# Order of the coarse score tiles in a decoder of eight cores, and four scrap buffers for their maxima

## The chip, the cores and the metric

The kernel runs on all eight cores of one Trainium2 chip. The metric is the device time in microseconds (us) of the slowest core. Each core runs one program on its five engines: TensorE (PE, the matrix unit), VectorE (DVE), ScalarE (ACT), GpSimd (POOL) and SyncE (SP, which only starts transfers here). The engines run their own streams of instructions and wait for each other through semaphores.

## The reference

The input x is 2 x 1024 x 128, float32. The output is x + branch(xn) + decoder(xn) with xn = layernorm(x). The branch is a gated linear recurrence with a normalised attention behind it; the change does not touch it. The decoder has four layers:

```python
L, H, NH, NKV, HD, FF, E, K = (4, 128, 16, 4, 64, 256, 8, 2)
def _attention(x, wq, wk, wv, wo, cos, sin, causal_bias):
    q, k, v = ...                     # x @ wq, x @ wk, x @ wv, split in heads
    q = q * c + _rot_half(q) * sn
    k = k * c + _rot_half(k) * sn
    ...                               # 4 query heads share one key head
    scores = jnp.einsum('bhqd,bhkd->bhqk', q, k) / jnp.sqrt(HD)
    scores = scores + causal_bias
    attn = jax.nn.softmax(scores, axis=-1)
    out = jnp.einsum('bhqk,bhkd->bhqd', attn, v)
    return out @ wo
...
for l in range(L):
    x = jnp.clip(x + _attention(_rms(x, ln1_w[l]), ...), -100.0, 100.0)
    x = jnp.clip(x + _moe(_rms(x, ln2_w[l]), ...), -100.0, 100.0)
```

`_moe` is a mixture of 8 experts of which each token takes the 2 with the largest router probability. The softmax needs the maximum of each query's scores over the keys that it may see; how these maxima are found is what the change is about.

## The kernel before

**Division.** Cores 0 to 3 hold batch element 0, cores 4 to 7 element 1. Each core computes layers 0 to 2 in full for its 1024 tokens (`layer_block`), and the last layer only for its own 256 tokens (`last_block`, with its own table of work; the change leaves it alone). So the cores do nearly the same work, with no exchange between layers.

**Pairs and steps.** The attention of a layer is cut into 16 pairs. A pair is two query heads, one in each row half of the contraction (64 rows each), times one half of the queries (512). Pairs 0 to 7 belong to the first half of the queries, 8 to 15 to the second half. A step is a tile of 128 keys (the last step of a pair does two): pairs 0 to 7 have 3 steps each, pairs 8 to 15 have 7, so a layer has 80 steps, 0 to 79. In a step PE computes the scores of both heads (`score`, L1101, into the pair of PSUM banks 0 and 1), ACT takes the exponential (`exponentials`, L1029), POOL masks diagonal tiles (L946), DVE and POOL add up the probabilities of one head each (L830 and L958), and two steps later PE multiplies the probabilities with the values (`mix`, L1121, bank 2). The score of a step can start only after the exponential of the step before has emptied banks 0 and 1.

**Units beside the steps.** All other work of the attention is cut into units that stand between the score and the mix of a step: norm, key, query and value projections, output pieces, router, the coarse scores, the maxima made of them, and others. `wanted` says when each is due, `schedule` places them, at most two in a step of the second half and three in one of the first. So each engine has a fixed order of instructions. The units share PSUM banks 3 to 7; `layer_banks` gives a unit the banks that were used least recently, one for most kinds, two for a coarse unit. A query projection is followed by a chain for the rotary embedding: SP swaps halves by a transfer, DVE multiplies with the cosines (`cosines`, L452), POOL with the sines and adds (`sines`, L459 and L462), ACT and DVE split the result in a high and a low part (`high` L478, `low` L490).

**Coarse units.** To know each query's maximum before the exponentials, PE computes the scores once more with the queries on the partitions (L716, high parts only). A coarse unit is one tile of 128 queries of a pair, for both heads, against up to 512 keys. A pair of the second half has eight: for each of its four query tiles qb (0 to 3) a unit of part 0, in which the keys are the 512 of the first half (called a first-half unit below), and one of part 1, in which they are the keys of the second half up to and with the diagonal tile, (qb + 1) x 128 columns (a diagonal unit). A pair of the first half has only the four diagonal units. DVE reduces a first-half unit to `earlier` (L508, one reduction for each head) and a diagonal unit to `maxima` (L510, a custom instruction that adds the causal mask, takes the maximum, and starts from `earlier`; its elementwise output goes to a scrap tensor, `unused`). When a pair's eight units are done, the maxima unit transposes the maxima, ACT negates them into `maxrow`, and SP copies them into `shift_row`, which the pair's score matmuls add in.

The eight units of a pair stand in a fixed row, called places 1 to 8 below. The coarse units of pairs 8 to 15 run ahead of the pairs themselves, in steps 17 to 68. Places 1 and 2 of pair 8 stand in step 17, 3 to 5 in step 18, 6 to 8 in step 19. The seven steps for the others are: pair 9 in 20 to 26, pair 10 in 27 to 33, pair 11 in 33 to 40, pair 12 in 41 to 47, pair 13 in 48 to 54, pair 14 in 55 to 61, pair 15 in 62 to 68; mostly one unit in a step, and places 7 and 8 (6 and 7 in pair 10) share one. The second unit of these steps is a query projection (steps 21, 28, 35, 42, 49, 56), the values (23), output pieces (29 to 32), the maxima and so on. `Picks` (L532 on) puts the choice of the experts on DVE around steps 57 to 60.

**What PE waits for.** Each matmul of a unit waits until its bank is read (`released`, called in `tensor_unit`). For a bank that a coarse unit had, this is DVE's count `s_max`, which rises by one with each L508 or L510. In the other direction DVE waits for `s_unit`. In `vector_unit`, L510 also waits until `s_max` has reached `done - 2`, twice the ordinal of the unit less 2, that is, until DVE's own work on the unit before the last one is over, because the two scrap tensors are written in turn.

Of the kernel before, what the change touches and what calls it, by code (L numbers as in the profile page):

```python
# [10 lines left out]
BF16 = mybir.dt.bfloat16  # L11
# [110 lines left out]
def coarse_units(h):  # L122

    qc = pair_of(h)[0]
    return [("coarse", h, qb, part) for qb in range(4) for part in range(1 - qc, 2)]


def coarse_keys(unit):
# [364 lines left out]
def vector_unit(dve, m, plan, n):  # L493

    unit = plan.units[n]
    kind = unit[0]
    if kind == "coarse":
        h, qb, part = unit[1:4]
        qc, done = pair_of(h)[0], 2 * plan.ordinal("coarse", n)
        dve.wait_ge(m.s_unit, n + 1)  # L500
        if qb == 0 and part == 1 and plan.count(("maxima", h - 2)):
            dve.wait_ge(m.s_maxrow, plan.count(("maxima", h - 2)))
        if part == 1 and done > 2:
            dve.wait_ge(m.s_max, done - 2)
        for i in range(2):
            bank, keys = m.bank[plan.banks[n][i]], coarse_keys(unit)
            if part == 0:
                dve.reduce_max(m.earlier[:, i, qb:qb + 1], bank[:, 0:HALF], AX.X).then_inc(m.s_max, 1)  # L508
            else:
                dve.tensor_tensor_reduce(out=m.unused[i][:, 0:keys], in0=bank[:, 0:keys], in1=m.causal[:, HALF - keys:HALF],  # L510
                                         scale=1.0, scalar=m.earlier[:, i, qb:qb + 1] if qc else -3e38, op0=ALU.add,
                                         op1=ALU.max, accum_out=m.maxima[h % 2][:, i, qb:qb + 1]).then_inc(m.s_max, 1)
    elif kind == "output" and unit[2] == OUTPUT_PIECES - 1:

        bq = unit[1]
        dve.wait_ge(m.s_unit, n + 1)
        a = m.x[:, bq, :, :]
        dve.tensor_tensor(a, m.bank[plan.banks[n][0]][:, :].rearrange("p (t c) -> p t c", c=C), a, ALU.add).then_inc(m.s_sum, 1)
        dve.wait_ge(m.s_sum, 2 * bq + 1)
        dve.tensor_scalar(a, a, -LIMIT, LIMIT, ALU.max, ALU.min).then_inc(m.s_sum, 1)  # L520
# [1248 lines left out]
def decoder_tensors(m):  # L1769
# [39 lines left out]
    m.square = m.sb("square", [P, HT, C])  # L1809
    m.maxima = [m.sb(f"maxima{i}", [P, 2, 4]) for i in range(2)]  # L1810
    m.earlier = m.sb("earlier", [P, 2, 4])
    m.unused = [m.sb(f"unused{i}", [P, HALF], BF16) for i in range(2)]
    m.maxrow = [m.sb(f"maxrow{i}", [8, P], F32R) for i in range(2)]
    m.stat = m.sb("stat", [P, 3, HALVES, HT])
    m.wq, m.wk, m.wv = m.sb("wq", [C, NH // 2, P]), m.sb("wk", [C, NKV // 2, P]), m.sb("wv", [C, NKV * HD])
# [885 lines left out]
```

## Time and profile before

| | |
|---|---|
| median of 3 runs | 1393.84 us (1393.41 to 1400.15) |
| profiled execution, its own time | 1391.62 us |
| its span on the slowest core (core 4) | 1389.9 us |
| spans of the eight cores | 1379.9 to 1389.9 us |
| mean granted clock of TensorE, by core | 0.954 to 0.960 |
| PE busy | 1236.8 us, 89% of the span |
| DVE busy | 944.2 us, 68% |
| POOL busy | 706.4 us, 51% |
| ACT busy | 633.1 us, 46% |

The profile comes from one execution, on the slowest core. Busy time is time in which an engine computes; waiting, branching and starting transfers don't count. The granted clock is the share of TensorE's full 2.4 GHz that the chip allowed; 0.5 is its lower level of 1.2 GHz. Engines are named PE, PEld (PE's loading of weights), DVE, ACT, POOL and SP; L716 is line 716 of the kernel. In a row, `out<-in` names the tensors, and what stands after `<-` in brackets is idle time of that engine ahead of the instruction and what ended it. Layer 0 starts step 0 at 133.9 us, layer 1 at 510.9 and layer 2 at 885.6.

### The profile page before, as it was taken

Reading aid. Unit: us, or ns where it says so; the run is one execution under the profiler, and the core shown is the slowest. Engines: PE = TensorE matmul, PEld = TensorE weight load, DVE = VectorE, ACT = ScalarE, POOL = GpSimd, SP = SyncE. Lnnn points to the kernel's source line nnn. Section 1 sums busy time; section 2 is a strip of 40 time slices with the busy share of each in tenths; the row PEclk is TensorE's granted clock in tenths of the full one; section 3 lists DMA queues with packets and bytes.
Section 4 is the critical chain, followed back from the end, with each engine's and each line's share of the span. In section 5 each row is a group of like instructions: output and inputs, shape, how many; then the busy total and the mean of one; then the engine's idle time right before and its main releaser. Section 6 shows DMA issues by size and latency. Waiting matters only on the chain. (4 is left out here: it accounts for less than half of the span.)

```text
span 1389.9 us, 22785 instructions; the slowest of 8 cores (1379.9 to 1389.9 us)
## 1 busy us (share of the span) xinstructions
PE 1236.8 (89%) x7758; PEld 739.0 (53%) x7758; DVE 944.2 (68%) x2046; ACT 633.1 (46%) x890; POOL 706.4 (51%) x732
## 2 busy tenths in 40 slices
PE   6997889998989979899999889889999898976886
PEld 3444445544468654454444677545544457863446
DVE  6966666699637576758985366767689844647864
ACT  5486545454534435444544343355455444223332
POOL 1022675576743537765756435375576653414551
PEclk9999989999999999999999999999999999977898
DMA  5012200000002321000000022210000001213001
GB/s 130 2 46 63 56 23 13 20 17 9 24 13 79 91 72 40 9 16 17 16 9 24 23 80 80 77 31 17 9 24 9 9 24 46 80 42 106 9 1 50
DMA packets 56962, 52.37 MB, mean 38 GB/s; under 512 B 10992, under 2 KB 45968, under 8 KB 56848
## 3 DMA queue, kind: packets, MB, share of 16 engines
q1 hardware_dynamic: 56848, 50.91, 13.5%
q8 instruction: 64, 1.05, 0.3%
q14 instruction: 50, 0.41, 0.1%
HBM read 32.58 MB, written 0.13 MB: 24 GB/s over the span
## 5 line engine op out<-in xcount | busy, mean ns | idle before, releaser
L1029 ACT ACTIVATE probs<-banks 128x768 f32<-128x768 f32 (+1 forms) x192 | 186.2, 970 | 212.5 <-PE banks L1101 198.3
L830 DVE TENSOR_TENSOR prob_sum<-prob_sum,probs 128x384 f32<-128x384 f32 (+1 forms) x192 | 194.5, 1013 | 61.9 <-POOL probs L946 42.0
L958 POOL TENSOR_TENSOR prob_sum<-prob_sum,probs 128x384 f32<-128x384 f32 (+1 forms) x192 | 223.7, 1165 | 5.1 <-POOL prob_sum L958 4.9
L1121 PE MATMUL banks<-probs,values 128*64 128x512 f32 (+3 forms) x960 | 190.6, 495 | 0.0
L508 DVE TENSOR_REDUCE earlier<-banks 128x1 f32<-128x512 f32 x192 | 123.2, 682 | 63.5 <-PE banks L716 63.4
L965 POOL TENSOR_TENSOR mixed<-mixed,recip 128x512 f32<-128x512 f32 x48 | 62.8, 1308 | 174.1 <-ACT recip L613 174.1
L716 PE MATMUL banks<-kh,qh 64*128 64x512 f32 (+3 forms) x576 | 124.8, 394 | 27.1 <-DVE maxima L510 17.8
L1101 PE MATMUL banks<-qh,kh 64*128 64x512 f32 (+2 forms) x576 | 115.0, 413 | 34.4 <-ACT probs L1029 22.8
L459 POOL TENSOR_TENSOR swapped<-swapped,sin 128x512 f32<-128x512 f32 x64 | 89.5, 1399 | 87.6 <-DMA swapped<-raw 63.1
L946 POOL TENSOR_SCALAR_AFFINE_SELECT probs<-probs 128x256 f32<-128x256 f32 x168 | 89.5, 546 | 86.5 <-ACT probs L1029 83.1
L510 DVE CUSTOM_DVE_ANT_0 unused<-banks,causal 128x128 bf16<-128x128 f32 (+1 forms) x192 | 86.2, 485 | 66.6 <-PE banks L716 63.6
L1101 PEld LDWEIGHTS banks<-qh,kh 64*128 64x128 f32 x576 | 54.0, 187 | 134.5 <-issue 58.8
L874 DVE TENSOR_TENSOR probs<-banks,prob_sum 128x1024 f32<-128x1024 f32 x48 | 58.7, 1223 | 92.5 <-ACT prob_sum L1054 67.3
L716 PEld LDWEIGHTS banks<-kh,qh 64*128 64x128 f32 x576 | 61.8, 188 | 103.3 <-issue 60.1
L510 DVE CUSTOM_DVE_ANT_0 unused<-banks,causal,earlier 128x128 bf16<-128x128 f32 (+1 forms) x192 | 97.4, 543 | 25.3 <-PE banks L716 23.5
L1054 ACT ACTIVATE prob_sum<-banks 128x1024 f32<-128x1024 f32 x48 | 49.2, 1026 | 120.7 <-PE banks L1141 120.6
L1174 PE MATMUL banks<-wd,probs 128*128 128x128 f32 x768 | 94.8, 276 | 8.7 <-DVE x L882 8.7
L462 POOL TENSOR_TENSOR rotated<-rotated,swapped 128x512 f32<-128x512 f32 x68 | 94.7, 1392 | 14.9 <-DVE rotated L452 10.1
L1174 PEld LDWEIGHTS banks<-wd,probs 128*128 128x128 f32 x768 | 92.2, 192 | 17.5 <-issue 14.8
L1101 PE MATMUL banks<-shift_row,one 64*128 64x512 f32 (+2 forms) x576 | 97.4, 351 | 0.0
L1101 PE MATMUL banks<-ql,kh 64*128 64x512 f32 (+2 forms) x576 | 97.1, 350 | 0.0
L1101 PE MATMUL banks<-qh,kl 64*128 64x512 f32 (+2 forms) x576 | 96.7, 350 | 0.0
(278 smaller groups left out, 2431.4 us busy)
## 6 DMA issues: line engine op xcount, KB each, us to landing
swapped<-raw SPq DMA_DIRECT2D x272, 64.0 KB, 2.0
wgu<-in_wg_dram SPq DMA_DIRECT2D x56, 128.0 KB, 2.1
wgu<-in_wu_dram SPq DMA_DIRECT2D x56, 128.0 KB, 2.3
wd<-in_wd_dram SPq DMA_DIRECT2D x56, 128.0 KB, 2.3
wq<-in_wq_pairs_dram SPq DMA_DIRECT2D x4, 512.0 KB, 3.4
wo<-in_wo_pairs_dram SPq DMA_DIRECT2D x4, 512.0 KB, 4.0
shift_row<-maxrow SPq DMA_DIRECT2D x104, 2.0 KB
mixed<-in_x_dram SPq DMA_DIRECT2D x2, 256.0 KB, 3.8
```

The costliest lines, as they stand in the source:

```text
L459: pool.tensor_tensor(to, to, rope_tables(m, plan.ropes[r])[1], ALU.mult).then_inc(m.s_sin, 1)
L462: pool.tensor_tensor(m.rotated[r % ROPES][:, :], m.rotated[r % ROPES][:, :], to, ALU.add).then_inc(m.s_rotated, 1)
L508: dve.reduce_max(m.earlier[:, i, qb:qb + 1], bank[:, 0:HALF], AX.X).then_inc(m.s_max, 1)
L510: dve.tensor_tensor_reduce(out=m.unused[i][:, 0:keys], in0=bank[:, 0:keys], in1=m.causal[:, HALF - keys:HALF], scale=1.0, scalar=m.earlier ...
L716: mm = pe.matmul(m.bank[plan.banks[n][i]][:, 0:keys], m.qh[q_slot(h)][rows, qb * P:(qb + 1) * P], m.kh[k_slot(kh)][gp][rows, 0:keys], star ...
L830: dve.tensor_tensor(to, to, m.probs[s % PROBS][:, 0, column:column + HALF - q0], ALU.add).then_inc(m.s_add_v, 1)
L946: pool.affine_select(out=part, in_=part, compare_op=ALU.is_ge, fill=0.0, base=0, pattern=[[0, 2], [1, P]], channel_multiplier=-1).then_inc ...
L958: pool.tensor_tensor(to, to, m.probs[s % PROBS][:, 1, column:column + HALF - q0], ALU.add).then_inc(m.s_add_p, 1)
L1029: act.activation(to[:, :, q0:HALF], scores.rearrange("p (i q) -> p i q", i=2)[:, :, q0:HALF], ACT.Exp, scale=1.0 / math.sqrt(HD)).then_inc ...
L1101: mm = pe.matmul(scores[:, i * HALF + column:i * HALF + column + HALF - q0], stationary[rows, keys], moving[rows, q0:HALF], start=(x == 0 ...
L1121: mm = pe.matmul(heads[i * HD:(i + 1) * HD, q0:HALF], m.values[k_slot(kh)][:, (kt + x) % 4, g * HD:(g + 1) * HD], probs[:, i, column:colum ...
L1174: mm = pe.matmul(m.down_bank[:, tt * C:(tt + 1) * C], m.act_in[i % 2][:, f * HALF + tt * P:f * HALF + (tt + 1) * P], m.wd[:, i % WRING, f, ...
```

## The change

The list of a pair's coarse units is built with the two loops exchanged: first the first-half units of all four query tiles, then the four diagonal ones. In columns per head the eight places were 512, 128, 512, 256, 512, 384, 512, 512 and are 512, 512, 512, 512, 128, 256, 384, 512. For pairs of the first half the list has only part 1 and stays as it is. The scrap output has four tensors instead of two, used by two units in turn, so the wait of L510 for DVE's own earlier work is for `done - 4` instead of `done - 2`. As `earlier` holds one value for each query tile and is now read by the diagonal units at the pair's end, the first first-half unit of a pair gets a wait for the last diagonal unit of the pair before.

```diff
--- before.py
+++ after.py
@@ -122,7 +122,7 @@
 def coarse_units(h):
 
     qc = pair_of(h)[0]
-    return [("coarse", h, qb, part) for qb in range(4) for part in range(1 - qc, 2)]
+    return [("coarse", h, qb, part) for part in range(1 - qc, 2) for qb in range(4)]
 
 
 def coarse_keys(unit):
@@ -498,16 +498,21 @@
         h, qb, part = unit[1:4]
         qc, done = pair_of(h)[0], 2 * plan.ordinal("coarse", n)
         dve.wait_ge(m.s_unit, n + 1)
+        if qb == 0 and part == 0 and ("coarse", h - 1, 3, 1) in plan.place:
+
+            dve.wait_ge(m.s_max, 2 * plan.count(("coarse", h - 1, 3, 1)))
         if qb == 0 and part == 1 and plan.count(("maxima", h - 2)):
             dve.wait_ge(m.s_maxrow, plan.count(("maxima", h - 2)))
-        if part == 1 and done > 2:
-            dve.wait_ge(m.s_max, done - 2)
+        if part == 1 and done > 4:
+
+            dve.wait_ge(m.s_max, done - 4)
         for i in range(2):
+            unused = m.unused[plan.ordinal("coarse", n) % 2 * 2 + i]
             bank, keys = m.bank[plan.banks[n][i]], coarse_keys(unit)
             if part == 0:
                 dve.reduce_max(m.earlier[:, i, qb:qb + 1], bank[:, 0:HALF], AX.X).then_inc(m.s_max, 1)
             else:
-                dve.tensor_tensor_reduce(out=m.unused[i][:, 0:keys], in0=bank[:, 0:keys], in1=m.causal[:, HALF - keys:HALF],
+                dve.tensor_tensor_reduce(out=unused[:, 0:keys], in0=bank[:, 0:keys], in1=m.causal[:, HALF - keys:HALF],
                                          scale=1.0, scalar=m.earlier[:, i, qb:qb + 1] if qc else -3e38, op0=ALU.add,
                                          op1=ALU.max, accum_out=m.maxima[h % 2][:, i, qb:qb + 1]).then_inc(m.s_max, 1)
     elif kind == "output" and unit[2] == OUTPUT_PIECES - 1:
@@ -1809,7 +1814,7 @@
     m.square = m.sb("square", [P, HT, C])
     m.maxima = [m.sb(f"maxima{i}", [P, 2, 4]) for i in range(2)]
     m.earlier = m.sb("earlier", [P, 2, 4])
-    m.unused = [m.sb(f"unused{i}", [P, HALF], BF16) for i in range(2)]
+    m.unused = [m.sb(f"unused{i}", [P, HALF], BF16) for i in range(4)]
     m.maxrow = [m.sb(f"maxrow{i}", [8, P], F32R) for i in range(2)]
     m.stat = m.sb("stat", [P, 3, HALVES, HT])
     m.wq, m.wk, m.wv = m.sb("wq", [C, NH // 2, P]), m.sb("wk", [C, NKV // 2, P]), m.sb("wv", [C, NKV * HD])
```

The planner gives each place the same step and the same banks as before, so the number of rows of every engine is the same, ACT, POOL and SP keep their order, and on PE and DVE only what stands at places 2 to 7 differs. Lines behind 510 move by 5 in the changed kernel (L716 is L721 there, L1101 is L1106, L1121 is L1126); L508 is L513 and L510 is L515.

PE in layer 0, place 2 of pair 14 in step 56, behind the four score terms, ahead of attention times values (L1121), the query projection (L695) and the next score; before:

```order
923 L716 MATMUL banks<-kh_11,qh_2 128x128 [waits max,high]
924 L716 MATMUL banks<-kh_11,qh_2 128x128 [waits logden]
925 L1121 MATMUL banks<-probs4,values0 64x512 [waits probs]
926 L1121 MATMUL banks<-probs4,values0 64x512
927 L695 MATMUL banks<-hT,wq 128x512 [waits hT,max]
928 L1101 MATMUL banks<-qh_0,kh_11 128x384 [waits probs]
```

and in the changed kernel:

```order
923 L721 MATMUL banks<-kh_01,qh_2 128x512 [waits max,high]
924 L721 MATMUL banks<-kh_01,qh_2 128x512 [waits logden]
925 L1126 MATMUL banks<-probs4,values0 64x512 [waits probs]
926 L1126 MATMUL banks<-probs4,values0 64x512
927 L700 MATMUL banks<-hT,wq 128x512 [waits hT,max]
928 L1106 MATMUL banks<-qh_0,kh_11 128x384 [waits probs]
```

The unit at place 2 goes from the 128 columns of the diagonal tile to the 512 of the first half's keys, and the rows around it stay.

PE in layer 0, step 61, where places 7 and 8 of pair 14 stand around a mix; before:

```order
971 L716 MATMUL banks<-kh_01,qh_2 128x512 [waits max,high]
972 L716 MATMUL banks<-kh_01,qh_2 128x512 [waits max]
973 L1121 MATMUL banks<-prob_sum1,values0 64x512 [waits taken,probs]
974 L1121 MATMUL banks<-prob_sum1,values0 64x512
975 L716 MATMUL banks<-kh_11,qh_2 128x512 [waits max,high]
976 L716 MATMUL banks<-kh_11,qh_2 128x512 [waits max]
```

and in the changed kernel:

```order
971 L721 MATMUL banks<-kh_11,qh_2 128x384 [waits max,high]
972 L721 MATMUL banks<-kh_11,qh_2 128x384 [waits max]
973 L1126 MATMUL banks<-prob_sum1,values0 64x512 [waits taken,probs]
974 L1126 MATMUL banks<-prob_sum1,values0 64x512
975 L721 MATMUL banks<-kh_11,qh_2 128x512 [waits max,high]
976 L721 MATMUL banks<-kh_11,qh_2 128x512 [waits max]
```

Place 7 has 384 columns instead of 512 and is a diagonal unit now; place 8 keeps its 512.

DVE in layer 0, steps 58 and 59, with places 4 and 5 of pair 14 around the cosines of the next query (L452) and the additions of probabilities (L830); before:

```order
497 L830 TENSOR_TENSOR prob_sum0<-prob_sum0,probs1 128x512 [waits pv,add_v,masked,pick]
498 L510 ISA unused0,maxima0<-banks,causal,earlier 128x256 [waits max,unit]
499 L510 ISA maxima0 128x1
500 L510 ISA unused1,maxima0<-banks,causal,earlier 128x256
501 L510 ISA maxima0 128x1
502 L452 TENSOR_TENSOR rotated1<-raw1,cos 128x512 [waits low,raw]
503 L830 TENSOR_TENSOR prob_sum0<-prob_sum0,probs2 128x384 [waits add_v,pv,masked]
504 L508 TENSOR_REDUCE earlier<-banks 128x1 [waits unit]
505 L508 TENSOR_REDUCE earlier<-banks 128x1
```

and in the changed kernel:

```order
495 L835 TENSOR_TENSOR prob_sum0<-prob_sum0,probs1 128x512 [waits pv,add_v,masked,pick]
496 L513 TENSOR_REDUCE earlier<-banks 128x1 [waits unit]
497 L513 TENSOR_REDUCE earlier<-banks 128x1
498 L452 TENSOR_TENSOR rotated1<-raw1,cos 128x512 [waits low,raw]
499 L835 TENSOR_TENSOR prob_sum0<-prob_sum0,probs2 128x384 [waits add_v,pv,masked]
500 L515 ISA unused2,maxima0<-banks,causal,earlier 128x128 [waits max,maxrow,unit]
501 L515 ISA maxima0 128x1
502 L515 ISA unused3,maxima0<-banks,causal,earlier 128x128
503 L515 ISA maxima0 128x1
```

Two custom instructions over 256 columns have given way to two reductions over 512 at place 4, and two reductions to custom instructions over 128 columns at place 5; the cosines stand behind place 4 as before.

DVE in layer 0, steps 60 and 61, with places 6 and 7 of pair 14 behind the last instruction of the experts' choice; before:

```order
516 L585 TENSOR_TENSOR share0<-pick,top 128x32 [waits pick]
517 L830 TENSOR_TENSOR prob_sum0<-prob_sum0,probs3 128x256 [waits pv,add_v,masked,pick]
518 L510 ISA unused0,maxima0<-banks,causal,earlier 128x384 [waits max,unit]
519 L510 ISA maxima0 128x1
520 L510 ISA unused1,maxima0<-banks,causal,earlier 128x384
521 L510 ISA maxima0 128x1
522 L508 TENSOR_REDUCE earlier<-banks 128x1 [waits unit]
523 L508 TENSOR_REDUCE earlier<-banks 128x1
```

and in the changed kernel:

```order
514 L590 TENSOR_TENSOR share0<-pick,top 128x32 [waits pick]
515 L835 TENSOR_TENSOR prob_sum0<-prob_sum0,probs3 128x256 [waits pv,add_v,masked,pick]
516 L515 ISA unused0,maxima0<-banks,causal,earlier 128x256 [waits max,unit]
517 L515 ISA maxima0 128x1
518 L515 ISA unused1,maxima0<-banks,causal,earlier 128x256
519 L515 ISA maxima0 128x1
520 L515 ISA unused2,maxima0<-banks,causal,earlier 128x384 [waits max,unit]
521 L515 ISA maxima0 128x1
522 L515 ISA unused3,maxima0<-banks,causal,earlier 128x384
523 L515 ISA maxima0 128x1
```

Place 6 goes from 384 to 256 columns, and place 7 from two reductions over 512 to custom instructions over 384.

## Rows read from the trace of the kernel before

**Rows 1.** Page, part 1: each engine's busy time, share of the span, instructions.
```profile
PE 1236.8 (89%) x7758; PEld 739.0 (53%) x7758; DVE 944.2 (68%) x2046; ACT 633.1 (46%) x890; POOL 706.4 (51%) x732
```

**Rows 2.** Stretches: from:to, length, busy PE, PEld, DVE, ACT, POOL, PEclk, DMA, GB/s.
```profile
570.40:576.00 5.60, 4.01 (x19) 1.91 (x18) 5.43 (x12) 1.45 (x3) 5.21 (x7) 0.77 0.00 1
655.80:675.10 19.30, 18.77 (x125) 9.08 (x124) 18.09 (x33) 10.48 (x15) 13.69 (x13) 1.00 0.06 15
714.40:720.40 6.00, 3.29 (x12) 1.79 (x13) 5.73 (x19) 0.57 (x1) 0.15 (x1) 0.70 0.01 3
946.00:952.00 6.00, 4.42 (x29) 1.89 (x28) 5.53 (x12) 2.77 (x5) 5.64 (x8) 1.00 0.01 2
```

**Rows 3.** Timeline of PE, steps 40 and 42: start us, length us, operation.
```profile
651.29 0.40 PE L716 MATMUL banks<-kh,qh 64*128 64x512 f32 x2
651.62 1.08 PE L1121 MATMUL banks<-prob_sum,values 128*64 128x512 f32 x4
...
659.53 0.22 PE L716 MATMUL banks<-kh,qh 64*128 64x128 f32 x2
659.68 1.08 PE L1121 MATMUL banks<-probs,values 128*64 128x512 f32 x4
660.69 0.70 PE L695 MATMUL banks<-hT,wq 128*128 128x512 f32 x1
```

**Rows 4.** Timeline of ACT, step 43; in brackets the idle time before it.
```profile
662.85 0.81 ACT L1029 ACTIVATE probs<-banks 128x768 f32<-128x768 f32 x1 [0.40 <-PE banks L1101]
```

**Rows 5.** Timeline of PE, step 61.
```profile
717.21 0.79 PE L716 MATMUL banks<-kh,qh 64*128 64x512 f32 x1 [2.71 <-DVE maxima L510]
```

**Rows 6.** Timeline of PE: step 17, behind step 37, ahead of step 41.
```profile
572.08 0.32 PE L716 MATMUL banks<-kh,qh 64*128 64x128 f32 x1 [1.59 <-DVE maxima L510]
...
644.89 0.50 PE L1101 MATMUL banks<-qh,kh 64*128 64x512 f32 x2 [0.16 <-ACT probs L1029]
...
654.48 0.50 PE L1101 MATMUL banks<-qh,kh 64*128 64x512 f32 x2 [1.35 <-ACT probs L1029]
```

**Rows 7.** Groups, PE: count, busy us, mean ns, idle before, its releasers.
```profile
L716 PE MATMUL banks<-kh,qh 64*128 64x512 f32 x288 | 73.3, 456 | 12.4 <-DVE maxima L510 12.0
...
L716 PE MATMUL banks<-kh,qh 64*128 64x128 f32 x96 | 14.4, 267 | 8.0 <-DVE maxima L510 5.4 <-ACT qh L478 2.5
```

**Rows 8.** The same view of DVE.
```profile
L508 DVE TENSOR_REDUCE earlier<-banks 128x1 f32<-128x512 f32 x192 | 123.2, 682 | 63.5 <-PE banks L716 63.4
...
L510 DVE CUSTOM_DVE_ANT_0 unused<-banks,causal,earlier 128x384 bf16<-128x384 f32 x48 | 27.5, 608 | 0.8 <-PE banks L716 0.7
...
L510 DVE CUSTOM_DVE_ANT_0 unused<-banks,causal,earlier 128x256 bf16<-128x256 f32 x48 | 21.2, 477 | 14.2 <-PE banks L716 13.7
...
L510 DVE CUSTOM_DVE_ANT_0 unused<-banks,causal,earlier 128x128 bf16<-128x128 f32 x48 | 14.8, 344 | 9.4 <-PE banks L716 8.8 <-ACT maxrow L634 0.5
```

**Rows 9.** Timeline of DVE, places 3 and 6 of pair 14.
```profile
703.46 1.29 DVE L508 TENSOR_REDUCE earlier<-banks 128x1 f32<-128x512 f32 x2 [1.19 <-PE banks L716]
...
716.54 0.61 DVE L510 CUSTOM_DVE_ANT_0 unused<-banks,causal,earlier 128x384 bf16<-128x384 f32 x1
```

**Rows 10.** Timeline of PE, step 19: places 6 and 7, the mix.
```profile
579.81 1.65 PE L716 MATMUL banks<-kh,qh 64*128 64x384 f32 x4
581.39 0.44 PE L1121 MATMUL banks<-probs,values 128*64 128x256 f32 x2
```

**Rows 11.** What line L510 waited for on DVE: idle us, times.
```profile
  DVE maxima L510: 0.7, 4
```

**Rows 12.** Timeline of DVE and POOL, step 45.
```profile
667.99 0.99 DVE L452 TENSOR_TENSOR rotated<-raw,cos 128x512 f32<-128x512 f32 x1
...
670.21 1.47 POOL L462 TENSOR_TENSOR rotated<-rotated,swapped 128x512 f32<-128x512 f32 x1
```

**Rows 13.** Timeline of DVE: two additions of 512 columns.
```profile
656.96 0.68 DVE L830 TENSOR_TENSOR prob_sum<-prob_sum,probs 128x512 f32<-128x512 f32 x1
...
664.20 1.75 DVE L830 TENSOR_TENSOR prob_sum<-prob_sum,probs 128x512 f32<-128x512 f32 x1
```

## The prediction

> **What bounds the kernel now.** I read the page's first part, then the table by stretches, then the timelines of TensorE (PE) and VectorE (DVE) step by step. The page gives PE 89% of the span and DVE 68% [rows 1], but an average over stages says little here: the coarse units of the second half run in three stretches of some 150 us, one per layer. In a regular pair of such a stretch (pair 11 into 12, 19.3 us for seven steps) PE is busy 18.77 us and DVE 18.09 us, all at the full clock of 2.4 GHz [rows 2]: both are nearly full, so the question at each place is which of them arrives last.
>
> The timeline of step 42 shows the usual case. The place-2 unit (two matmuls of 128 columns) starts at 659.53, attention x values at 659.68, the query projection at 660.69 [rows 3]. ScalarE's exponential of the next step then starts 0.40 us after ScalarE had run dry, released by PE's score [rows 4]. PE has no gap there, so whatever is added to PE in such a step lengthens the step.
>
> The other case is a DVE backlog. A coarse unit takes two of the five unit banks, so its second matmul waits for the first maximum of the unit two places back. In step 61, where DVE also picks experts, PE stands 2.71 us for DVE [rows 5], and right afterwards the clock is at its lower level of 1.2 GHz: mean granted 0.70 over 6.0 us [rows 2]. The same happens in step 17 after 1.59 us [rows 6], with 0.77 over 5.6 us in one layer and no loss (1.00) in another [rows 2]. Units waiting for DVE cost PE 12.0 us of shown idle time on 512-column matmuls and 5.4 on 128-column ones [rows 7].
>
> **The change, part by part.** The number of instructions, their sizes and the steps that hold them stay; only which unit stands at which of a pair's eight places changes, for pairs 8 to 15 of three layers. In columns per head the places held 512, 128, 512, 256, 512, 384, 512, 512; now 512, 512, 512, 512, 128, 256, 384, 512. The last layer and the pairs 0 to 7 keep their order.
>
> *PE, place 2.* 512 columns stand where 128 stood. From the start of a 512-column unit to the start of what follows it is 651.62 - 651.29 = 0.33 us, for 128 columns 659.68 - 659.53 = 0.15 [rows 3]: 0.18 us more. In pairs 9, 11, 12, 13, 14 and 15 it stands in a step in which PE has no gap (the query projection or the transposed maxima share it): 6 x 0.18 = 1.08 us a layer. In pair 10, place 2 (+0.18) and place 4 (256 to 512, about +0.12 by the same slope) are given back at places 5 and 6 (-0.18, -0.06) and 7 (-0.06), since the output projection keeps PE full in all these steps: 0. The two matmuls of a unit start within 0.01 us and use different row halves, so I count their columns once. TensorE: Matmul & The Clock Gate, section Back-to-back issue gap, in the Trainium skill states N/2.4 + 2.5 ns from one matmul to the next at full clock; by it the 384 columns are an estimated 0.16 us, and the sum would be 0.4 us lower over three layers.
>
> *PE, places 4 to 7 elsewhere.* Place 4 costs about 0.12 us in pair 9, whose step 23 also projects the values (+0.12). In the other pairs it falls into a step with 0.16 us of PE idle time that ends with the exponential [rows 6], which covers it; without this cover it would be 0.12 each in four pairs. The lighter places 5 and 6 stand in steps that the exponential bounds, so nothing comes back there. Place 7 (512 to 384) helps in two full steps, 54 and 68: -0.12 together.
>
> *DVE.* A first-half unit takes two reductions of 682 ns (1.20 us from start to start of the next work), a diagonal unit two of 344, 477 or 608 ns for 128, 256 or 384 columns [rows 8], pitches of 0.55, 0.81 and 1.07 us. Counted from the start of place 3, the new order puts DVE 0.39 us later after place 4, 0.26 us earlier after place 5 and 0.52 earlier after place 6. Place 2's extra 0.65 us vanishes where DVE waits for PE anyway: 1.19 us ahead of place 3 in pair 14 [rows 9].
>
> *Step 61, the costliest wait.* The second matmul of place 8 waits for the first maximum of place 6, which starts at 716.54 and takes 0.61, so until 717.15; PE starts at 717.21 [rows 5, 9]. After the change place 6 starts 0.26 us earlier and its first maximum is 477 ns instead of 608: 0.26 + 0.13 = 0.39 us less a layer, of 2.71. The 0.18 of place 2 shifts both engines alike. The clock still falls after what is left, 2.3 us, since it fell after 1.59.
>
> *Steps 17 to 19, pair 8.* The wait of 1.59 us is for pair 7 and stays; the matmul behind it has 512 columns now (+0.18). In step 19, places 6 and 7 start at 579.81 and the work behind them only at 581.39 [rows 10], 1.58 us for matmuls worth some 0.6: their banks wait for DVE. Places 5 and 6 are now short on DVE, so the release comes 0.1 us earlier for place 7 and 0.4 for place 8, and 384 fewer columns are in these two steps: I take -0.33. Together -0.15 us.
>
> *Buffers and waits.* The four scrap buffers remove only waits of DVE for its own last unit: 0.7 us in four cases over the whole run [rows 11], none of them on PE's way: 0. The new wait ahead of the first-half unit of a pair stands directly behind the previous pair's last unit only at the start of pair 8 and 9; it holds up DVE by about 0.15 us (0.7/4), and behind it are reductions whose banks PE does not want for over 1 us: 0. If PE wanted them, it would be 0.3 a layer.
>
> *The rotary chain.* The cosines of the next query stand behind place 4 and come up to 0.39 us later. In pair 12 they start at 667.99 and take 0.99; GpSimd's addition that needs them starts at 670.21, busy until then [rows 12]: 1.2 us of cover. In pair 14 there is none, but there the delay lies under the 2.7 us wait of step 61. Without cover it would be 0.39 in five pairs.
>
> **Sum.** 1.08 + 0.12 - 0.12 - 0.39 - 0.15 = +0.54 us a layer, +1.6 us for three. The profiled execution took 1391.62 us, 1.7 over its span; so 1393.2. The median of the runs is 2.2 above it: 1393.84 + 1.6 = 1395.4 us. About 0.5% (7 us) is what a measurement of this kernel can tell from no change, so this forecast is "same".
>
> **Rivals.**
>
> *The added columns are hidden.* If ScalarE's idle 0.40 us [rows 4] comes from something other than PE's work, the 1.08 costs nothing: 1.6 - 3.2 = -1.6, 1392.2 us. Against it: PE has no gap in these steps. Chance 0.10.
>
> *The clock stays up after step 61.* A loss of level costs (1 - 0.70)/0.5 x 6.0/2 = 1.8 us by one row and 1.3 by the other of [rows 2], say 1.55. If the shorter wait avoids it in all layers: 1.6 - 4.65 = -3.0, 1390.8 us. Against it: the step-17 wait is shorter still and mostly loses it. Chance 0.11.
>
> *Slower: the clock falls where it now holds.* Places 5 to 7 are lighter, so PE idles longer in steps 38 to 40 and 24 to 26. Ahead of step 41 it stands 1.35 us, and the clock stays up (the 19.3 us behind it run at 1.00 [rows 2]); in step 17 it stands 1.59 and falls [rows 6]. The change adds 0.05 to 0.1 to the 1.35. If this decides, at two places in three layers: 6 x 1.55 = 9.3, with 1.6 makes 1404.7 us. It decides from somewhere between 1.35 and 1.59. At one of the places: 1400. Chance 0.10.
>
> *DVE and GpSimd meet differently.* DVE's addition of 512 columns takes 1.75 us at 664.20 beside GpSimd and 0.68 at 656.96 [rows 13]. If one more addition ahead of the step-61 wait is drawn out by up to 1.07 us, it is +3.2, 1398.6; one fewer, 1392.2. SBUF — State Buffer, section Who interferes with whom, in the Trainium skill says that only a DVE instruction with two SBUF inputs blocks against GpSimd's reads, and a reduction never. By that rule the moved units, which read PSUM and at most one SBUF tensor, change nothing themselves, and only the shifted additions can. Chance 0.12, half each way.
>
> *That the change does not do what it says* is excluded: the order of instructions shows it.
>
> **How the numbers follow.** The forecast has 0.57; the five cases sum to one. Range: the hidden case and the clock case reach down to 1390.8, with the scatter of the median under it 1389; up, the meeting case and one clock place reach 1400, and the shown runs scatter to 1400.15: 1402. Beyond it lie the full clock case and tails, under 2 in 10. Faster by over 0.5% needs the hidden and the clock case at once (1.6 - 3.2 - 4.65 = -6.2) and a little more, or a backlog that held PE without a visible gap: 0.10. Slower: the slower rival and a part of the meeting case: 0.15. Same: 0.75.
>
> **What would show it.** Right: step 42 0.18 us longer with the query projection later by as much; PE's wait in step 61 at 2.3 us; the work behind place 7 in step 19 at least 0.1 us sooner; GpSimd's addition in pair 12 not waiting for the cosines. Wrong: a clock loss in steps 38 to 42; the wait of step 61 gone or grown; steps of pairs 9 to 15 shorter than before, which would mean that DVE's backlog had held them without a gap to show it.

## The result: 0.36% slower, and where it shows

Over 20 runs each the changed kernel took 1399.74 us in the median, the kernel before 1394.83; the ratio is 1.0036, 95% interval [1.0019, 1.0052]. The ratio leaves out the runs in the chip's slower state, in which the cores of one die run at a lower clock and the time is some per cent longer. That is +5.0 us (2.6 to 7.3) where +1.6 was forecast: inside the stated range and within 0.5%, but a loss about three times the one forecast. The profiled execution (1398.16 us, span 1396.4, slowest core 1) has PE busy longer and DVE shorter than [rows 1]:

```profile
PE 1244.0 (89%) x7758; PEld 741.5 (53%) x7758; DVE 932.3 (67%) x2046; ACT 633.6 (45%) x890; POOL 701.4 (50%) x732
```

Eight cores and three layers give 24 samples of each step, measured from exponential to exponential. This is the median over the samples without a stretch at 1.2 GHz in them or just ahead (in step 61 these are only 6 of 24 before and 7 after); steps not listed changed by 0.05 us or less.

| step | before | after | change |
|---|---|---|---|
| 17 | 4.52 | 4.70 | +0.18 |
| 19 | 4.08 | 3.59 | -0.49 |
| 21, 28, 35, 42, 56 | | | +0.17 or +0.18 each |
| 23, 24, 25 | | | +0.12, -0.12, +0.12 |
| 30, 31, 32 | | | +0.12, -0.12, -0.11 |
| 39 | 4.21 | 4.66 | +0.46 |
| 46 | 2.60 | 2.75 | +0.15 |
| 49, 53, 54 | | | +0.05, -0.20, +0.14 |
| 60, 61 | 2.68, 5.50 | 2.77, 4.93 | +0.09, -0.57 |
| 63, 68 | | | +0.11, -0.05 |
| all from 17 to 79 | 195.32 | 196.08 | +0.76 |

So undisturbed steps cost +2.3 us in three layers, near the forecast of +1.6. Most of the rest is the clock. Before, no layer has a stretch at 1.2 GHz between steps 33 and 48; after, 12 of 24 have one around step 41. The timeline of PE and then that of POOL in steps 39 and 40, core 1, layer 1:

```profile
650.25 0.34 PE L721 MATMUL banks<-kh,qh 64*128 64x384 f32 x2
650.52 1.08 PE L1126 MATMUL banks<-prob_sum,values 128*64 128x512 f32 x4
651.53 0.50 PE L721 MATMUL banks<-kh,qh 64*128 64x512 f32 x2
653.86 0.50 PE L1106 MATMUL banks<-qh,kh 64*128 64x512 f32 x2 [1.83 <-ACT probs L1034]
```

```profile
649.08 1.47 POOL L459 TENSOR_TENSOR swapped<-swapped,sin 128x512 f32<-128x512 f32 x1
650.63 1.60 POOL L462 TENSOR_TENSOR rotated<-rotated,swapped 128x512 f32<-128x512 f32 x1
```

PE's wait ahead of step 41's scores is 1.83 us, 1.35 in [rows 6]. The table by stretches shows what follows in 5 us, on core 1 and, at the same place of its program, on core 0:

```profile
653.80:658.80 5.00, 4.94 (x22) 1.99 (x22) 2.36 (x6) 1.96 (x4) 0.53 (x1) 0.66 0.00 2
```

```profile
658.10:663.10 5.00, 4.91 (x31) 2.40 (x33) 3.93 (x8) 2.56 (x5) 1.66 (x2) 1.00 0.01 2
```

PE is equally busy, but at a mean granted clock of 0.66 it does 22 matmuls instead of 31. On core 1 steps 40 and 41 take 2.79 and 5.17 us instead of 2.39 and 4.00: 1.57 us a case, or 2.4 us on a mean core if half of its three layers have one.

The gains are there too: step 61's wait has shrunk from 2.71 to 2.22 us, and in step 19 place 7 waits only 0.31:

```profile
579.54 0.61 PE L721 MATMUL banks<-kh,qh 64*128 64x384 f32 x2 [0.31 <-DVE earlier L513]
580.08 0.87 PE L1126 MATMUL banks<-probs,values 128*64 128x256 f32 x8
...
718.06 0.50 PE L721 MATMUL banks<-kh,qh 64*128 64x512 f32 x1 [2.22 <-DVE maxima L515]
```

### The profile page after: what moved, and what is told of

Same layout as the page of the kernel before. It is cut to its first block and busy times, and to the rows that moved or that the text cites. A ratio compares the mean times of both kernels' runs of the same rounds, so it can differ in the third digit from the quotient of the medians.

```text
span 1396.4 us, 22802 instructions; the slowest of 8 cores (1383.2 to 1396.4 us)
## 1 busy us (share of the span) xinstructions
PE 1244.0 (89%) x7758; PEld 741.5 (53%) x7758; DVE 932.3 (67%) x2046; ACT 633.6 (45%) x890; POOL 701.4 (50%) x732
## 3 DMA queue, kind: packets, MB, share of 16 engines
q8 instruction: 64, 1.05, 0.3%
## 5 line engine op out<-in xcount | busy, mean ns | idle before, releaser
L835 DVE TENSOR_TENSOR prob_sum<-prob_sum,probs 128x384 f32<-128x384 f32 (+1 forms) x192 | 182.7, 952 | 61.4 <-POOL probs L951 42.0
L1126 PE MATMUL banks<-probs,values 128*64 128x512 f32 (+3 forms) x960 | 189.6, 492 | 0.0
L513 DVE TENSOR_REDUCE earlier<-banks 128x1 f32<-128x512 f32 x192 | 122.8, 682 | 78.7 <-PE banks L721 78.0
L1106 PE MATMUL banks<-qh,kh 64*128 64x512 f32 (+2 forms) x576 | 114.6, 415 | 38.3 <-ACT probs L1034 23.4
L721 PE MATMUL banks<-kh,qh 64*128 64x512 f32 (+3 forms) x576 | 122.2, 392 | 21.9 <-DVE maxima L515 14.1
L459 POOL TENSOR_TENSOR swapped<-swapped,sin 128x512 f32<-128x512 f32 x64 | 88.8, 1388 | 82.8 <-DMA swapped<-raw 57.9
L951 POOL TENSOR_SCALAR_AFFINE_SELECT probs<-probs 128x256 f32<-128x256 f32 x168 | 83.7, 511 | 88.9 <-ACT probs L1034 88.8
L515 DVE CUSTOM_DVE_ANT_0 unused<-banks,causal 128x128 bf16<-128x128 f32 (+1 forms) x192 | 85.2, 484 | 63.2 <-PE banks L721 62.6
L1106 PEld LDWEIGHTS banks<-qh,kh 64*128 64x128 f32 x576 | 53.6, 186 | 138.5 <-ACT probs L1034 58.4
L721 PEld LDWEIGHTS banks<-kh,qh 64*128 64x128 f32 x576 | 60.8, 188 | 97.4 <-issue 61.3
L515 DVE CUSTOM_DVE_ANT_0 unused<-banks,causal,earlier 128x128 bf16<-128x128 f32 (+1 forms) x192 | 96.1, 542 | 18.8 <-PE banks L721 18.8
L462 POOL TENSOR_TENSOR rotated<-rotated,swapped 128x512 f32<-128x512 f32 x68 | 96.8, 1424 | 17.9 <-DVE rotated L452 13.5
L1106 PE MATMUL banks<-ql,kh 64*128 64x512 f32 (+2 forms) x576 | 96.9, 353 | 0.0
L1106 PE MATMUL banks<-shift_row,one 64*128 64x512 f32 (+2 forms) x576 | 96.6, 352 | 0.0
L1106 PE MATMUL banks<-qh,kl 64*128 64x512 f32 (+2 forms) x576 | 96.4, 352 | 0.0
```

Of the source, the lines that this page charges most:

```text
L459: pool.tensor_tensor(to, to, rope_tables(m, plan.ropes[r])[1], ALU.mult).then_inc(m.s_sin, 1)
L462: pool.tensor_tensor(m.rotated[r % ROPES][:, :], m.rotated[r % ROPES][:, :], to, ALU.add).then_inc(m.s_rotated, 1)
L515: dve.tensor_tensor_reduce(out=unused[:, 0:keys], in0=bank[:, 0:keys], in1=m.causal[:, HALF - keys:HALF], scale=1.0, scalar=m.earlier[:, i ...
L721: mm = pe.matmul(m.bank[plan.banks[n][i]][:, 0:keys], m.qh[q_slot(h)][rows, qb * P:(qb + 1) * P], m.kh[k_slot(kh)][gp][rows, 0:keys], star ...
L835: dve.tensor_tensor(to, to, m.probs[s % PROBS][:, 0, column:column + HALF - q0], ALU.add).then_inc(m.s_add_v, 1)
L951: pool.affine_select(out=part, in_=part, compare_op=ALU.is_ge, fill=0.0, base=0, pattern=[[0, 2], [1, P]], channel_multiplier=-1).then_inc ...
```

## Why step 39 is longer

ScalarE's queue has, ahead of the exponential that opens step 40, the copy `qh` of query 12 (L478), which waits for POOL's two rotary instructions. The timeline of ACT after:

```profile
652.26 0.62 ACT L478 CAST qh<-rotated 128x512 fp32r<-128x512 f32 x1 [2.64 <-POOL rotated L462]
652.79 1.02 ACT L1034 ACTIVATE probs<-banks 128x1024 f32<-128x1024 f32 x1
```

So this step is bound by POOL, in both kernels: ACT's row of before is the first of the next lines. Before, POOL's two instructions took 1.29 and 1.35 us:

```profile
652.88 0.62 ACT L478 CAST qh<-rotated 128x512 fp32r<-128x512 f32 x1 [2.21 <-POOL rotated L462]
```

```profile
650.13 1.29 POOL L459 TENSOR_TENSOR swapped<-swapped,sin 128x512 f32<-128x512 f32 x1
651.50 1.35 POOL L462 TENSOR_TENSOR rotated<-rotated,swapped 128x512 f32<-128x512 f32 x1
...
652.80 1.45 POOL L958 TENSOR_TENSOR prob_sum<-prob_sum,probs 128x384 f32<-128x384 f32 x1
654.41 0.74 POOL L958 TENSOR_TENSOR prob_sum<-prob_sum,probs 128x256 f32<-128x256 f32 x1 [0.17 <-POOL prob_sum L958]
```

Now DVE, before and then after, in the same steps:

```profile
650.16 1.54 DVE L830 TENSOR_TENSOR prob_sum<-prob_sum,probs 128x256 f32<-128x256 f32 x1
...
652.70 0.69 DVE L490 TENSOR_TENSOR kl<-rotated,kh 128x512 fp32r<-128x512 f32 x1
...
654.51 1.18 DVE L490 TENSOR_TENSOR ql<-rotated,qh 128x512 fp32r<-128x512 f32 x1
```

```profile
648.45 0.94 DVE L835 TENSOR_TENSOR prob_sum<-prob_sum,probs 128x256 f32<-128x256 f32 x1
...
650.13 0.97 DVE L490 TENSOR_TENSOR kl<-rotated,kh 128x512 fp32r<-128x512 f32 x1
```

Before, DVE's addition started 0.03 us behind L459 and was itself drawn out to 1.54 us. After, the light places 5 and 6 have brought DVE forward: the addition starts 0.63 us ahead of L459, `kl` 0.50 us ahead of L462, and now POOL's instructions are drawn out. DVE, less loaded, gets in front of an engine that ScalarE and PE wait for. The Trainium skill, SBUF — State Buffer, section Who interferes with whom, states that issue order, not the shape of the operation, decides who blocks when both read SBUF through the shared port; the trace agrees (same two instructions, 0.94 and 1.47 us or 1.54 and 1.29).

## The experiments

Ratios are to the kernel before on the same chip. "Mean span" is the mean of the eight cores' spans over the runs, against that of before; it scatters less than the slowest core.

**1. The new order without the buffers.**

```diff
-        if part == 1 and done > 4:
-            dve.wait_ge(m.s_max, done - 4)
+        if part == 1 and done > 2:
+            dve.wait_ge(m.s_max, done - 2)
...
-            unused = m.unused[plan.ordinal("coarse", n) % 2 * 2 + i]
+            unused = m.unused[i]
```

> The new order alone: two scrap tensors and the wait for `done - 2` as before, and the new wait for the last unit of the pair before. My theory: the four buffers bring nothing, so this is the changed kernel again: ratio to before 1.0036, between 1.002 and 1.005; step 39 takes 4.66 us (4.21 before), and about half of the 24 layers (8 cores x 3) have a stretch at 1.2 GHz around step 41, where before has none. Rival (the looser wait lets DVE run into GpSimd's work): step 39 stays at 4.21 us, no such stretches, ratio near 1.001.

Ratio 1.0042 [1.0005, 1.0080], mean span +5.6 us (standard error 1.1), step 39 4.66 us, low stretches around step 41 in 16 of 24 layers. The order alone is the change.

**2. All of the change but the order.**

> All of the change but the order: four scrap tensors, the wait for `done - 4` in the diagonal units of pairs 0 to 7 (pairs 8 to 15 keep `done - 2`, which covers `earlier` in the old order), and the new wait for the last unit of the pair before. The change in pairs 8 and 14 alone gave 1.8 us in undisturbed steps and yet a mean span 0.7 us over before. My theory (waits and buffers bring and cost nothing): ratio 1.000, mean span within 0.8 us of before. Rival (they cost something outside steps 17 to 79, about 2.5 us): mean span 2 us or more over before, ratio 1.0015 to 1.002.

Ratio 0.9996 [0.9987, 1.0005], mean span -0.2 us (standard error 0.4), no step moved by 0.05 us. Buffers and waits bring and cost nothing.

**3. All pairs but 11, and 4. pair 11 alone.** With `PAIRS_NEW` as (8, 9, 10, 12, 13, 14, 15) or (11,), and `done - 2` kept in the pairs of the old order:

```diff
-    return [("coarse", h, qb, part) for part in range(1 - qc, 2) for qb in range(4)]
+    if h in PAIRS_NEW:
+        return [("coarse", h, qb, part) for part in range(2) for qb in range(4)]
+    return [("coarse", h, qb, part) for qb in range(4) for part in range(1 - qc, 2)]
```

> The change in all pairs of the second half but pair 11, whose places 1 to 8 stand in steps 33 to 40. My theory: the loss sits in pair 11. Of the +0.75 us a layer that undisturbed steps of the changed kernel show, pair 11 has +0.62; and the stretches at 1.2 GHz around step 41 come from PE's wait of 1.83 us ahead of it, which goes back to 1.35. So step 39 takes 4.21 us, no low stretch around step 41, and the ratio to before is 0.999 (0.997 to 1.001). Rival (the added columns of place 2 in six pairs are the loss, and the low stretches are chance): ratio 1.003.

> The change in pair 11 alone, the other half of the same question. My theory: step 35 is 0.17 us longer, step 39 0.46 us; half of the layers have a low stretch around step 41, at 1.55 us each; +1.9 us direct and about +2.3 by the clock on a mean core, more on the slowest of eight: ratio 1.003 to 1.005, as much as the whole change. Rival (spread over the pairs): one seventh of the loss, ratio 1.0005.

Without pair 11: ratio 0.9976 [0.9938, 1.0015], step 39 at 4.20 us, no low stretch around step 41, undisturbed steps +0.09 us a layer. Pair 11 alone: steps 35 and 39 +0.17 and +0.46, no other step moved, low stretches in 17 of 24. Its ratio, 0.9990 [0.9958, 1.0022], does not confirm the forecast 1.003. On the chip of numbers 1, 3, 4 and 5 the times are longer (the median of before was 1412), and in the profiles of these four the granted clock is lower over long stretches outside steps 33 to 48; which core is the slowest depends on those too. The stretch from 20 to 120 us of core 0 in number 3, at a mean granted clock of 0.81 (0.96 in the profile of before):

```profile
20.00:120.00 100.00, 94.62 (x440) 46.75 (x438) 75.92 (x115) 68.99 (x104) 19.03 (x19) 0.81 0.12 30
```

The mean span is +2.8 us (1.2) for pair 11 alone, +0.1 (1.7) without it. By steps and low stretches the loss sits in pair 11; by the ratio that stays unproven.

**5. `kl` moved behind place 7.**

```diff
+                for r in ropes_at(s - LOW_LAG - 1):
+                    if plan.ropes[r] == ("key", 1, 1):
+                        low(dve, m, plan, r)
                 for r in ropes_at(s - LOW_LAG):
-                    low(dve, m, plan, r)
+                    if plan.ropes[r] != ("key", 1, 1):
+                        low(dve, m, plan, r)
```

> The changed kernel, with one thing moved on DVE: the low part of key (1, 1) (L490, `kl`), which stands in step 39 behind place 6, is computed in step 40 behind place 7. In the changed kernel it starts 2.0 us into step 39, beside GpSimd's two rotary instructions (1.47 and 1.60 us long there); before it started 3.5 us in, beside the end of them (1.29 and 1.35). Theory A (these two instructions are drawn out by `kl`, and ScalarE's `qh` and with it the exponential of step 40 wait for them): step 39 falls from 4.66 to 4.3 us or less, PE's wait ahead of step 41 to 1.5 or less, the low stretches there mostly vanish, ratio to before 0.9995 to 1.001. Theory B (they are drawn out by the custom instructions of place 6, which read the mask and write scrap): step 39 stays above 4.55, low stretches in half of the layers, ratio 1.003.

Step 39 falls to 4.33 us, and a low stretch is left in 1 of 24 layers. The timelines of POOL, of DVE (the first custom instruction of place 7) and of PE:

```profile
667.74 1.47 POOL L459 TENSOR_TENSOR swapped<-swapped,sin 128x512 f32<-128x512 f32 x1
669.29 1.27 POOL L462 TENSOR_TENSOR rotated<-rotated,swapped 128x512 f32<-128x512 f32 x1
```

```profile
669.29 0.62 DVE L515 CUSTOM_DVE_ANT_0 unused<-banks,causal,earlier 128x384 bf16<-128x384 f32 x1 [0.42 <-PE banks L721]
```

```profile
672.18 0.50 PE L1110 MATMUL banks<-qh,kh 64*128 64x512 f32 x2 [1.50 <-ACT probs L1038]
```

L462 is back at 1.27 us beside the custom instructions of place 7, so `kl` is what drew it out (0.33 us, where the two overlapped for 0.47), and those, with one input in PSUM and one in SBUF, do not. L459 keeps 1.47, since DVE's addition still starts first: the 0.12 us that are left. The ratio, 1.0019 [0.9985, 1.0054], is inconclusive, and the mean span, +4.5 us (1.4) against the +5.6 of number 1 on the same chip, does not show the repair either: it is shown in the steps alone.

**6. `qh` behind the exponential, in the changed kernel.**

```diff
+                for r in ropes_at(s - HIGH_LAG - 1):
+                    if plan.ropes[r][1] in (12,):
+                        high(act, m, plan, r)
                 for r in ropes_at(s - HIGH_LAG):
-                    high(act, m, plan, r)
+                    if plan.ropes[r][1] not in (12,):
+                        high(act, m, plan, r)
```

> The changed kernel, with one instruction moved on ScalarE: the high part of query 12 (L478, `qh`) stands behind the exponential of step 40 instead of ahead of it. In the changed kernel that exponential starts 2.4 us after its scores are done, because `qh` waits in front of it for GpSimd's rotary instructions. My theory (the changed order hurts in step 39 only through this queue): step 39 falls from 4.66 us to 3.5 or less, steps 39 and 40 together by 0.5 to 1.7 us (DVE is nearly full there), PE's wait ahead of step 41 falls under 1 us and the low stretches around it vanish; ratio to before 0.997 to 1.000. Rival (DVE's backlog or the value matmuls hold PE there, and the exponential only looks late): steps 39 and 40 together keep their 7.05 us, the low stretches stay in half of the layers, ratio 1.003.

Ratio 1.0006 [0.9990, 1.0021], mean span +1.6 us (0.5). Steps 39 and 40 together take 5.25 us instead of 7.05, and no layer has a low stretch there. But step 41 grows by 1.42: PE waits now ahead of the denominators, for POOL's last addition. These are the timelines of PE and POOL here, and that of PE at the same place in number 10, the kernel before with the same move of `qh`. Here the profile names DVE, the last of several semaphores, with the addition ending at 658.22, 0.26 us ahead of PE; in number 10 it names POOL, whose addition ends 0.25 us ahead:

```profile
658.48 1.08 PE L754 MATMUL banks<-prob_sum,ones 128*64 128x512 f32 x4 [1.66 <-DVE maxima L515]
```

```profile
657.25 0.97 POOL L963 TENSOR_TENSOR prob_sum<-prob_sum,probs 128x256 f32<-128x256 f32 x1 [0.17 <-POOL prob_sum L963]
```

```profile
659.53 1.04 PE L749 MATMUL banks<-prob_sum,ones 128*64 128x512 f32 x3 [1.33 <-POOL prob_sum L958]
```

So the queue was the way into step 39, and POOL is the bound of steps 39 to 41 together; undisturbed steps gain only 0.33 us a layer over the changed kernel.

**7. Pair 11 with the small unit kept at place 2**, the other pairs in the old order, with `done - 2` in all.

```diff
+    if h == 11:
+        return [("coarse", h, qb, part) for qb, part in ((0, 0), (0, 1), (1, 0), (2, 0), (3, 0), (1, 1), (2, 1), (3, 1))]
```

> Pair 11 alone in a third order: 512, 128, 512, 512, 512, 256, 384, 512 columns, that is, the small diagonal unit stays at place 2 and place 5 stays at 512, all else as before. My theory (in the changed kernel the light place 5 lets DVE reach `kl` 1.5 us sooner, before GpSimd's rotary addition has begun, and this addition is drawn out): here `kl` starts after that addition as before, so step 39 stays at 4.2 us (up to 4.3), step 35 at 3.03 without the 0.17, no low stretches around step 41, ratio 1.000 (0.998 to 1.002). Rival (any move of large reductions within the pair disturbs step 39): step 39 over 4.4 us and low stretches, ratio 1.002.

Steps 35 and 39 came as expected (3.03 and 4.20 us), and still the ratio is 1.0013 [0.9993, 1.0032], mean span +3.0 us (0.7): step 41 is 0.32 us longer, with low stretches in 7 layers. The same collision has moved one pair of instructions on, in POOL and DVE:

```profile
659.98 1.25 POOL L964 TENSOR_TENSOR prob_sum<-prob_sum,probs 128x256 f32<-128x256 f32 x1 [0.17 <-POOL prob_sum L964]
```

```profile
659.95 0.68 DVE L492 TENSOR_TENSOR ql<-rotated,qh 128x512 fp32r<-128x512 f32 x1
```

`ql` starts 0.03 us ahead of POOL's addition and draws it out to 1.25 us. Before, it started 0.10 us behind: `ql` took 1.18, the addition 0.74 (both above). My theory had the mechanism and not its next place.

**8. Pairs 8 and 14 alone** (`PAIRS_NEW` as (8, 14)); **9. this with `qh` of queries 10 and 12 behind the exponentials** (the edit of number 6 with (10, 12)); **10. that edit alone.**

> The change in pairs 8 and 14 alone, where the undisturbed steps of the changed kernel are shorter (steps 17 to 19: -0.31 us, steps 55 to 61: -0.30 us a layer). My theory (each pair's price stands by itself): step 19 at 3.59 us, step 61 at 4.93, every other step as before, no stretch at 1.2 GHz around step 41; -1.8 us in all, ratio to before 0.9987 (0.996 to 1.001). Rival (the two gains depend on the other pairs running ahead in the new order): step 61 stays at 5.50 us, ratio 1.000.

> The candidate for a faster kernel: the new order in pairs 8 and 14 alone, and the high parts of queries 10 and 12 behind the exponentials of steps 26 and 40 instead of ahead of them (in before these exponentials start 1.6 and 1.95 us after their scores are done). My theory: -1.8 us by the two pairs, and -0.5 to -1.3 us a layer at each of the two places: -4.8 to -9.6 us in all, ratio 0.993 to 0.997. Rival (PE is full in the steps behind, so only idle time of PE is moved): -1.8 us, ratio 0.9987.

> The kernel before, with the high parts of queries 10 and 12 (L478) behind the exponentials of steps 26 and 40 and nothing else changed. With the new order in pairs 8 and 14 beside it, this gave 0.9977 and a mean span 4.2 us under before, where undisturbed steps count -0.41 us a layer at the first place, -0.14 at the second and -0.61 for the two pairs. My theory (the two edits add up): -1.7 us, ratio 0.999. Rival (the gain comes from the clock, since PE waits in two short pieces and not in one long one): 3 us or more, ratio 0.998 or less.

| | undisturbed steps, a layer | ratio | mean span (standard error) |
|---|---|---|---|
| 8 | -0.58 | 1.0003 [0.9981, 1.0025] | +0.7 us (0.6) |
| 9 | -1.18 | 0.9977 [0.9951, 1.0003] | -4.2 (0.8) |
| 10 | -0.47 | 1.0007 [0.9993, 1.0021] | +1.4 (0.6) |

The steps of the two add up (0.58 + 0.47 = 1.05, against 1.18), the times do not: 8 and 10 gain in the steps what their times do not show. Number 9 misses its forecast: the steps give 3.5 us instead of at least 4.8, and the ratio is above the forecast 0.997. It is the only kernel whose mean span is clearly under before, and the interval of its ratio still holds 1. Untouched stretches take part in this: the experts' phase behind a layer lasted 112.6 to 119.2 us over all profiles, and TensorE lost in it as much clock as 3 to 29 us at 1.2 GHz would cost. Why one kernel meets more of that than another stays open.

**11. and 12. Before and after once more.**

> The kernel before, once more, for a second profiled execution on the chip of the other three and for the scatter of the comparison. Expected of every theory: ratio 1.000 (0.998 to 1.002), steps 17 to 79 as in the first profile, no stretch at 1.2 GHz around step 41. Open is what the stretches outside these steps show: the first profile had TensorE at the lower level for 7 us ahead of the first step and 53 us behind the last, the experiments 9 to 13 and 55 to 64; if this one has as much as they, the first was a favourable execution; if it has as little, the changed kernels lose something there.

> The changed kernel, once more, beside the others. My theory: +2.2 us in undisturbed steps, +2.3 us by the low stretches around step 41 in about half of the layers, little else: the mean span of the eight cores 3 to 5 us over before, ratio 1.0035 (1.002 to 1.005). Rival (a part of the loss lies outside steps 17 to 79, in the experts' phase, where the waits of the maxima also changed): mean span 5 us over before or more, with the phases between the layers longer at the same share of low clock.

Before: ratio 1.0002 [0.9991, 1.0014], no low stretch around step 41. After: 1.0031 [1.0016, 1.0046], mean span +4.4 us (0.7), every step within 0.02 us of the first profile, low stretches around step 41 in 13 of 24. Ahead of the first step and behind the last, before had TensorE low for 8 and 56 us in this profile: the 7 and 53 of the first were favourable. Steps 17 to 79, low stretches included, average 197.9 us a layer over three profiles with the old order (the two of before and number 2) and 199.0 over the two with the new: +3.5 us in three layers, of the 4.4.

## The prediction, step by step

- **The sum.** +0.54 us a layer forecast, +0.76 measured in undisturbed steps. It came out near because misses cancel: the +0.46 of step 39 and the +0.15 of step 46 were not in it, the gains of steps 19 and 61 were larger than taken. That the time stayed within 0.5% is luck in part, since the clock around step 41 stood in a rival and not in the sum.
- **Place 2.** 6 x 0.18 forecast; 0.17 to 0.18 in steps 21, 35, 42 and 56, 0.11 in 63, 0.05 in 49: 0.87 instead of 1.08.
- **Pair 10.** "0" forecast, +0.06 measured.
- **Places 4 to 7.** +0.12 in step 23 as forecast. "Nothing comes back" held: the -0.12 of step 24 returns as +0.12 in step 25, since ScalarE's `qh` waits there for POOL as in step 39. The 0.16 us cover of place 4 held in steps 37, 44, 51 and 58. The -0.12 of steps 54 and 68 came out near by luck: step 54 is 0.14 us longer and step 68 only 0.05 shorter, and the -0.20 is in step 53, where POOL's rotary instructions end sooner (3.90 us behind the exponential of step 52 instead of 4.44).
- **Step 61.** -0.39 forecast, -0.57, less +0.09 in step 60. The wait of 2.22 us still drops the clock in most layers, as forecast: 19 of 24 have a low stretch in steps 61 and 62, before 21. The rival in which it stays up fell.
- **Steps 17 to 19.** -0.15 forecast, -0.31: +0.18 was right, the release in step 19 was worth 0.49 instead of 0.33.
- **The rotary chain.** This step failed. I counted 1.2 us of cover in pair 12 with the durations of before and looked only at when the cosines start. L459 no longer starts behind the cosines but in the same moment (669.48), runs in 1.28 us and the cosines take 1.83 (0.99 in [rows 12]), so L462 waits for them after all, which was to be the sign of a wrong forecast here: the timelines of DVE and POOL in step 45, after.

```profile
669.48 1.83 DVE L452 TENSOR_TENSOR rotated<-raw,cos 128x512 f32<-128x512 f32 x1
```

```profile
669.48 1.28 POOL L459 TENSOR_TENSOR swapped<-swapped,sin 128x512 f32<-128x512 f32 x1
671.45 1.46 POOL L462 TENSOR_TENSOR rotated<-rotated,swapped 128x512 f32<-128x512 f32 x1 [0.70 <-DVE rotated L452]
```

  The two start within 0.013 us of each other in all 24 layers of this profile. In 18 the cosines are drawn out as here, in 6 it is L459 (1.83, the cosines 0.68); step 46 is 2.75 and 2.69 us then, 2.60 before.

- **The slower rival**, at 0.10. It is what happened, and a clock loss in steps 38 to 42 was a sign of being wrong: the clock falls where it held, behind the wait ahead of step 41, at the price I gave (1.55 forecast, 1.57 measured). The step that failed is "the change adds 0.05 to 0.1 to the 1.35". It added 0.48, because I put that wait down to PE's lighter places, while its row names ScalarE, and behind ScalarE stands POOL. I asked what DVE's lead would release, not what it would meet. The second place of this rival, steps 24 to 26, kept its clock.
- **DVE and GpSimd meet differently** had its sign open; two meetings (step 39, and `ql` in number 7) show that it follows from who starts first, and the tie of step 45 goes either way. I cited a rule on which instructions collide and left out who wins; and my "only" was too narrow for the cited section of the Trainium skill (SBUF — State Buffer, Who interferes with whom), which also names the two-port modes of DVE; no run here shows those.
- **Buffers and new wait.** 0, right by number 2.

How often the level fell ahead of or in step 41, by PE's wait there: 1.35 us, none of 120 layers (both profiles of before, numbers 2, 3 and 8); 1.50 us, 1 of 24; 1.83 us, 58 of 96. The rival's "between 1.35 and 1.59" was a fair guess, but it is a chance and not a switch. Nor does the length of the wait settle it alone: number 7 has 1.39 us there and 0.25 more in the middle of step 41, and the level fell in 7 of 24; number 6 has 1.65 us in the middle of step 41, and it fell in none. What else decides is not shown.

## What to carry to other kernels

Where two engines share a path to memory, making one lighter can turn round who starts first, and draw out the other: ahead of a reordering, list the pairs of instructions with two memory inputs on DVE and GpSimd that lie within a microsecond, and ask which of them somebody waits for. Follow a wait to its end: a row that says "PE waits for ScalarE" is only the first link, and the next is what stands ahead in ScalarE's queue. And a wait of TensorE that grows from 1.35 to 1.83 us amid full work can cost three times its growth by the clock, here in 58 of 96 layers.

## What was not expected of the hardware

That 0.03 us in the starts decide between 0.74 and 1.25 us for one instruction of GpSimd, in all 24 samples alike. And that the granted clock, after the same wait of 1.83 us in the same program, falls in some layers and not in others.
